# Selective attention: mask in the next turn, and average over heads by products with diagonal matrices

### What does this kernel compute?

```python
scores = jnp.einsum('bthd,bghd->bhtg', Q, K) / np.sqrt(DH)
scores = jnp.where(vision_mask[:, None, None, :], scores, -jnp.inf)
topv, topi = jax.lax.top_k(scores, K_TOP)                # K_TOP = 32
probs = jax.nn.softmax(topv, axis=-1)
attn = jnp.zeros_like(scores).at[bi, hi, ti, topi].set(probs)
attn_mean = attn.mean(axis=1)                            # over the 4 heads
V = x_vision @ Wv
c_t = jnp.einsum('btg,bgd->btd', attn_mean, V) * text_mask[..., None]
x = layernorm(x_text, g_norm_in, b_norm_in)
scale_in, shift_in = jnp.split(c_t @ W_film_in + b_film_in, 2, axis=-1)
x = x * (1.0 + mod_gate * scale_in) + mod_gate * shift_in
y = s4d(x, ...)                                          # long convolution, by products with Fourier matrices
scale_out, shift_out = jnp.split(c_t @ W_film_out + b_film_out, 2, axis=-1)
y = y * (1.0 + mod_gate * scale_out) + mod_gate * shift_out
xt = x_text + y
h = layernorm(xt, g_ffn, b_ffn)
xt = xt + jax.nn.gelu(h @ W1 + b1, approximate=False) @ W2 + b2
return layernorm(xt, g_norm_out, b_norm_out)
```

### What was edited?

The score tile becomes two, one for each parity of the batch. Masking, sum and reciprocal leave the turn in which the batch is T and are done one turn later, when it is F, after the input normalisation of the new T. VectorE no longer forms the mean. ScalarE writes, for each head and lane, the identity matrix scaled row by row by the reciprocal of the total (with the text mask and the 1/4), and TensorE adds four products of masked exponentials with these diagonal matrices, which gives the mean already transposed. VectorE adds the feed-forward sum ahead of the update of u, no longer behind it, and GpSimd's addition of the output bias stands behind the first scaling of rows, no longer ahead of it.

```diff
--- before.py
+++ after.py
@@ -2290,7 +2290,7 @@
     top = sb("top", [P, heads, LANES])
     best = sb("best", [P, heads, LANES, 8])
     total = sb("total", [P, heads, LANES])
-    mean = sb("mean", [P, LANES, NCTX])
+    shares = sb("shares", [P, heads, LANES, P])
     mean_t = sb("mean_t", [NCTX, LANES, P])
     c_t = sb("c_t", [P, DK, LANES, P])
 
@@ -2303,8 +2303,8 @@
     xl = [reused(2, [P, LANES, D]) for _ in range(2)]
     xt_base = [reused(2, [P, LANES, D]) for _ in range(2)]
     mods_in = reused(2, [P, LANES, 2 * D])
-    score = reused(2, [P, heads, LANES, NCTX])
-    rest = reused(2, [P, heads, LANES, NCTX])
+    score = [reused(2, [P, heads, LANES, NCTX]), sb("score1", [P, heads, LANES, NCTX])[:, :, :, :]]
+    rest = [reused(2, [P, heads, LANES, NCTX])] * 2
     y = reused(2, [P, LANES, D])
     xt = reused(2, [P, LANES, D])
     h = reused(2, [P, LANES, D])
@@ -2319,7 +2319,7 @@
     rows_ready, b1_psum, w1_ready = sig("rows_ready"), sig("b1_psum"), sig("w1_ready")
 
     once = ("ctx_copied", "kv_ready", "kv_copied", "xl_ready", "xl_t_psum", "xl_t_ready", "q_psum", "q_ready",
-            "scores_half", "scores_psum", "scores_kept", "struck", "exped", "mean_ready", "mean_t_psum", "mean_t_ready", "c_psum",
+            "scores_half", "scores_psum", "scores_kept", "struck", "exped", "total_ready", "shares_ready", "mean_t_psum", "mean_t_ready", "c_psum",
             "c_ready", "film_in_psum", "film_in_ready", "film_out_psum", "film_out_ready", "u_ready", "base_ready",
             "y_psum", "xt_made", "h_ready", "h_t_psum", "h_t_ready", "ffn_psum", "ffn_kept", "x_biased", "x_updated")
     twice = ("freq_psum", "spec_ready", "stats_a", "rstd_a", "stats_b", "rstd_b")
@@ -2363,11 +2363,11 @@
                     scale_rows(pool, chain, "a", 2 * i + 1)
                 if now:
                     i, p = now
+                    scale_rows(pool, chain, "b", 2 * i)
                     need(pool, "xl_ready", i)
                     pool.tensor_tensor(both_tiles(i), both_tiles(i),
                                        rows["b_norm_out"][:, :].unsqueeze(1).to_broadcast([P, LANES, D]),
                                        ALU.add).then_inc(sig("x_biased").sem, 1)
-                    scale_rows(pool, chain, "b", 2 * i)
                     scale_rows(pool, chain, "b", 2 * i + 1)
                 if F:
                     i, p = F
@@ -2438,38 +2438,29 @@
             def x_tile(i):
                 return lambda s: w.x_res[:, i * LANES + s, :]
 
-            def choose(i):
+            def choose(i, p):
                 lanes = [(hd, s) for hd in range(heads) for s in range(LANES)]
                 for turn in range(top_k // 8):
-                    src = score if turn == 0 else rest
+                    src = score[p] if turn == 0 else rest[p]
                     for hd, s in lanes:
                         ins = dve.max(best[:, hd, s, :], src[:, hd, s, :])
                     link(ins)
                     for hd, s in lanes:
-                        ins = dve.match_replace(rest[:, hd, s, :], best[:, hd, s, :], src[:, hd, s, :], STRUCK)
+                        ins = dve.match_replace(rest[p][:, hd, s, :], best[:, hd, s, :], src[:, hd, s, :], STRUCK)
                     link(ins)
                     if turn == 0:
                         link(dve.tensor_scalar(top[:, :, :], best[:, :, :, 0], -scale, None, ALU.mult))
                         dve.engine_nop().then_inc(sig("struck").sem, 1)
 
-            def average(i):
+            def average(i, p):
                 need(dve, "exped", i)
-                link(dve.scalar_tensor_tensor(score, rest, STRUCK, score, ALU.is_equal, ALU.mult))
-                link(dve.tensor_reduce(total[:, :, :], score, AX.X, ALU.add))
+                link(dve.scalar_tensor_tensor(score[p], rest[p], STRUCK, score[p], ALU.is_equal, ALU.mult))
+                link(dve.tensor_reduce(total[:, :, :], score[p], AX.X, ALU.add))
                 link(dve.reciprocal(total[:, :, :], total[:, :, :]))
                 link(dve.tensor_tensor(total[:, :, :], total[:, :, :],
                                        text[:, bass.ds(i * LANES, LANES)].unsqueeze(1)
                                        .to_broadcast([P, heads, LANES]), ALU.mult))
-                need(dve, "mean_t_psum", i - 1)
-                for s in range(LANES):
-                    ins = dve.tensor_scalar(mean[:, s, :], score[:, 0, s, :], total[:, 0, s:s + 1], None, ALU.mult)
-                link(ins)
-                for hd in range(1, heads):
-                    for s in range(LANES):
-                        ins = dve.scalar_tensor_tensor(mean[:, s, :], score[:, hd, s, :], total[:, hd, s:s + 1],
-                                                       mean[:, s, :], ALU.mult, ALU.add)
-                    link(ins)
-                dve.engine_nop().then_inc(sig("mean_ready").sem, 1)
+                dve.engine_nop().then_inc(sig("total_ready").sem, 1)
 
             def iteration(T, F, now):
                 chain.restart_always()
@@ -2508,6 +2499,8 @@
                         ins = dve.scalar_tensor_tensor(u_in[p][:, s, :], u_in[p][:, s, :], r[:, s:s + 1],
                                                        rows["b_norm_in"][:, :], ALU.mult, ALU.add)
                     link(ins)
+                if F:
+                    average(*F)
                 if now:
                     i, p = now
                     need(dve, "film_out_ready", i)
@@ -2520,8 +2513,9 @@
                 if T:
                     i, p = T
                     need(dve, "scores_psum", i)
+                    need(dve, "mean_t_psum", i - 2)
                     places = [P, 2, heads, NCTX]
-                    link(dve.tensor_tensor(score.rearrange("p (k h) l j -> p k (h l) j", k=2),
+                    link(dve.tensor_tensor(score[p].rearrange("p (k h) l j -> p k (h l) j", k=2),
                                            w.psum[:, 0:2, 0:4 * NCTX].rearrange("p k (x j) -> p k x j", j=NCTX),
                                            vision[:, i, :].unsqueeze(1).unsqueeze(1).to_broadcast(places), ALU.add))
                     dve.engine_nop().then_inc(sig("scores_kept").sem, 1)
@@ -2529,8 +2523,13 @@
                     i, p = now
                     normalise("b", 2 * i, lambda s: xt[:, s, :], h).then_inc(sig("h_ready").sem, 1)
                 if T:
-                    choose(T[0])
-                    average(T[0])
+                    choose(*T)
+                if now:
+                    i, p = now
+                    need(dve, "ffn_psum", i)
+                    link(dve.tensor_tensor(xt, w.psum[:, 4:6, 0:D], xt, ALU.add))
+                    dve.engine_nop().then_inc(sig("ffn_kept").sem, 1)
+                    stats("b", 2 * i + 1, lambda s: xt[:, s, :])
                 if F:
                     i, p = F
                     need(dve, "film_in_ready", i)
@@ -2539,10 +2538,6 @@
                     dve.engine_nop().then_inc(sig("u_ready").sem, 1)
                 if now:
                     i, p = now
-                    need(dve, "ffn_psum", i)
-                    link(dve.tensor_tensor(xt, w.psum[:, 4:6, 0:D], xt, ALU.add))
-                    dve.engine_nop().then_inc(sig("ffn_kept").sem, 1)
-                    stats("b", 2 * i + 1, lambda s: xt[:, s, :])
                     centre("b", lambda s: xt[:, s, :], y, "g_norm_out")
                     r = norms["b"][2]
                     need(dve, "rstd_b", 2 * i + 1)
@@ -2578,6 +2573,13 @@
                                    ACT.Copy).then_inc(sig("q_ready").sem, 1)
                 if F:
                     i, p = F
+                    need(act, "total_ready", i)
+                    need(act, "mean_t_psum", i - 1)
+                    for hd in range(heads):
+                        for s in range(LANES):
+                            ins = act.activation(shares[:, hd, s, :], w.ident[:, :], ACT.Copy,
+                                                 scale=total[:, hd, s:s + 1])
+                    ins.then_inc(sig("shares_ready").sem, 1)
                     need(act, "mean_t_psum", i)
                     act.activation(mean_t[:, :, :], w.psum[0:NCTX, 2, 0:LANES * P].rearrange(
                         "p (l t) -> p l t", t=P), ACT.Copy).then_inc(sig("mean_t_ready").sem, 1)
@@ -2608,7 +2610,7 @@
                     need(act, "struck", i)
                     for hd in range(heads):
                         for s in range(LANES):
-                            last = act.activation(score[:, hd, s, :], score[:, hd, s, :], ACT.Exp, scale=scale,
+                            last = act.activation(score[p][:, hd, s, :], score[p][:, hd, s, :], ACT.Exp, scale=scale,
                                                   bias=top[:, hd, s:s + 1])
                     last.then_inc(sig("exped").sem, 1)
                 if F:
@@ -2711,9 +2713,11 @@
                     if isinstance(i, int) and i == 0:
```

(6 more changed lines are left out.)

### Where does the old version spend its time?

One profiled execution on the slowest core, in us unless ns is written; L12 is line 12 of the kernel. 1 busy time (PEld: TensorE's weight loads), 2 busy tenths in 40 slices (PEclk: granted clock), 3 DMA queues, 4 the chain that ended last, 5 costly groups with the idle time before them and its releaser, 6 DMA issues. The chain is left out here.

```text
span 4634.9 us, 72082 instructions
## 1 busy us (share of the span) xinstructions
PE 4151.4 (90%) x23376; PEld 3267.9 (71%) x23376; DVE 3322.0 (72%) x7934; ACT 2232.4 (48%) x5314; POOL 529.9 (11%) x982
## 2 busy tenths in 40 slices
PE   7998988999699999999999999999985888888686
PEld 6876766777387877778777777777863665656555
DVE  6985667666677777777777677777767888876455
ACT  3545655555365565655555555565531232322332
POOL 1331010111500000000000000001142111111300
PEclk9998999999799999999999999999975999989699
DMA  3000000000000000000000000000020000000101
GB/s 93 0 0 37 0 1 0 0 0 0 18 3 2 4 2 4 1 2 4 2 4 2 4 1 2 4 2 2 1 72 1 1 1 0 0 1 0 40 0 36
DMA packets 33797, 40.58 MB, mean 9 GB/s; under 512 B 5550, under 2 KB 30006, under 8 KB 33466
## 3 DMA queue, kind: packets, MB, share of 16 engines
q1 hardware_dynamic: 32732, 37.03, 2.7%
q10 hardware_dynamic: 800, 0.33, 0.0%
HBM read 32.90 MB, written 4.19 MB: 8 GB/s over the span
## 5 line engine op out<-in xcount | busy, mean ns | idle before, releaser
L1739 ACT ACTIVATE global_prob_t_high<-psum 128x512 fp32r<-128x512 f32 x960 | 570.7, 601 | 588.9 <-PE psum L1853 588.9
L1647 DVE TENSOR_TENSOR global_prob_t_low<-psum,global_prob_t_high 128x512 fp32r<-128x512 f32 x960 | 657.2, 690 | 251.0 <-ACT global_prob_t_high L1739 237.0
L1653 DVE TENSOR_REDUCE global_top<-psum 128x1 f32<-128x480 f32 x1024 | 666.9, 658 | 110.8 <-PE psum L1813 106.3
L1811 PE MATMUL psum<-global_prob_t_high,global_v_low 128*128 128x512 f32 x960 | 455.6, 475 | 1.0
L1811 PE MATMUL psum<-global_k_high,global_q_low 128*128 128x480 f32 x1024 | 390.6, 381 | 17.4 <-ACT spare L1760 14.8
L1813 PE MATMUL psum<-global_k_high,global_q_high 128*128 128x480 f32 x1024 | 391.1, 382 | 0.0
L1812 PE MATMUL psum<-global_k_low,global_q_high 128*128 128x480 f32 x1024 | 388.9, 380 | 0.0
L1812 PE MATMUL psum<-global_prob_t_low,global_v_high 128*128 128x512 f32 x960 | 379.7, 396 | 0.0
L1813 PE MATMUL psum<-global_prob_t_high,global_v_high 128*128 128x512 f32 x960 | 379.6, 395 | 0.0
L1760 ACT ACTIVATE spare<-psum,global_bias 128x480 f32<-128x480 f32 x512 | 337.8, 664 | 16.5 <-DVE global_bias L1656 15.1
L1760 ACT ACTIVATE global_prob<-psum,global_bias 128x480 f32<-128x480 f32 x512 | 337.9, 663 | 1.2
(11 more groups left out here) (455 smaller groups left out, 8593.3 us busy)
## 6 DMA issues: line engine op xcount, KB each, us to landing
x_res<-in_x SPq DMA_DIRECT2D x8, 512.0 KB, 9.8
moe_we<-in_expert_t SPq DMA_DIRECT2D x8, 512.0 KB, 7.6
out<-x_res SPq DMA_DIRECT2D x4, 1024.0 KB, 8.5
cho_wqkv<-in_L_ffn_Wqkv SPq DMA_DIRECT2D x2, 1536.0 KB
self_ctx_t<-in_ctx_t SPq DMA_DIRECT2D x2, 1440.0 KB, 13.6
sel_w<-in_L_xattn_W SPq DMA_DIRECT2D x2, 1024.0 KB, 11.2
global_ctx_t<-in_ctx_t SPq DMA_DIRECT2D x1, 1440.0 KB
sel_ctx_t<-in_ctx_t SPq DMA_DIRECT2D x1, 1440.0 KB
```

The lines of the kernel that those rows point to most:

```text
L1647: dve.tensor_tensor(dst, psum, high.bitcast(F32), ALU.subtract).then_inc(ready.sem, 1)
L1653: ins = dve.tensor_reduce(top[:, c:c + 1], w.psum[:, c, 0:chunk], AX.X, ALU.max)
L1739: act.activation(dst, psum, ACT.Copy).then_inc(ready.sem, 1)
L1811: pe.matmul(to, lhs_low, rhs_high, start=start, stop=False)
```

### How long did it take before?

| what | value |
|---|---|
| median of three runs | 4632.93 us (4632.79 to 4633.71) |
| profiled execution, its time | 4636.67 us |
| its span | 4634.9 us |
| the stage's loop in the span | about 3550 to 4330 us |
| busy in 3900 to 4000 us | PE 84.0, DVE 79.4, ACT 32.4, POOL 14.7 us |
| granted TensorE clock in 3900 to 4000 us | 0.91 of full |
| VectorE, first product of the mean (L2465), 2 a turn | 280 ns each |
| VectorE, further products of the mean (L2469), 6 a turn | 341 ns each |
| VectorE's wait for the exponentials (L2457), 3700 to 4200 us | 29.5 us in 11 times |
| VectorE's wait for rstd before the output (L2551), the same stretch | 9.4 us in 11 times |
| VectorE's wait for the convolution (L2515), the same stretch | 21.6 us in 10 times |
| TensorE's wait for the normalised x (L2676), the same stretch | 26.6 us in 10 times |

### What happened to the run time?

Slower: a run takes 0.52% more time than it did.

The changed kernel took 4653.99 us (median of five runs, 4652.94 to 4664.45), the kernel before 4632.93 us: ratio 1.0052, 95% interval 1.0041 to 1.0064, slower by half a per cent. The changed kernel's runs fell on two levels, three near 4653 and two near 4664 us; the profiled execution is one of the longer ones (4664.45 us, span 4662.6 us), so its trace shows some 10 us more than the median does.

The account below looks back on a forecast made before the run. A new loop through VectorE, ScalarE and TensorE was taken to bound: 15.1 + 3.3 + 2.4 + 1.2 + 24.3 = 46.3 us, with hand-overs 46.5 against 46.7. Over 14 full turns about 3 us less: 4630 us, range 4606 to 4654.

Parts of the forecast that it names:

- a sum of one loop through three engines: Turn through VectorE, ScalarE and TensorE: 46.3 us, with hand-overs 46.5, against 46.7 before.
- stay within 0.2%: Whole kernel's time within 0.2% of before: chance 0.37, against 0.36 for faster and 0.27 for slower.
- the term for the diagonal products: On TensorE, eight products in place of two transposes of the mean: 1.2 us against 0.43.
- The path: Exponentials leave the TensorE-VectorE loop; the new loop runs from feed-forward sum through VectorE, ScalarE, TensorE to the next sum.
- TensorE's own order: TensorE's instructions in a turn need 44 to 45 us and do not bind.
- Up to the products: VectorE from feed-forward sum through input normalisation 15.1 us; masking, total and reciprocal 3.3; ScalarE's copies 2.4.
- Behind the products: From the end of the transposed mean to the end of the feed-forward sum: 24.3 us.
- The other side: TensorE's pause for shares halves the clock through FiLM products: 3.5 us a turn, about 4680 us; slower by over 0.2%, chance 0.27.

### Why was the prediction wrong?

The prediction said 4630 us, a little faster than before, from a sum of one loop through three engines, and held it likeliest, by a little, that the time would stay within 0.2%. The kernel took 4654 us, slower by 0.5%. The step that failed is the term for the diagonal products, put at 1.2 us, where they took 3.38 us on average: it left out that each is two instructions, and kept the half clock behind the new pause out of the sum, in a rival.

The main cause is TensorE's clock behind a new wait. Masking one turn later leaves the total, and ScalarE's eight scaled copies of the identity, to be made while TensorE, done with the scores, has nothing else in its order: it waits 2.9 us a turn. In the turn shown its granted clock is at half (0.50) when the copies are ready, and over 13 turns the diagonal products, the context rows and the FiLM products behind the wait took 11.30 us a turn where they need 8.30. With five products that nobody reads put into that wait they took 8.30 us in all 13 turns, and the kernel fell from 4654 to 4618 us, under the 4631 of the kernel before, run beside it, though the diagonal products started no earlier. So the slow clock is what turned a small gain into a loss.

Below, a turn of TensorE has three stretches: A, from the end of the feed-forward products to the start of the diagonal products (before: of the two transposes of the mean); B, from there to the feed-forward transposes; and C, from these to the end of the feed-forward products.

Point by point:

- The path. The prediction took the exponentials out of the loop and put in their place: feed-forward sum, VectorE up to the reciprocal, ScalarE's copies, diagonal products, and on to the next feed-forward sum. The waits of the trace after fit that loop: TensorE waits for the shares (29.0 us in 10 turns) and VectorE for the feed-forward sum, as foreseen (100.2 us in 10 turns). TensorE's own order was put at 44 to 45 us; with the diagonal products kept but not the deferral, a whole turn took 43.22 us, waits included, so that figure was too high.
- Up to the products it reckoned 15.1 + 3.3 + 2.4 = 20.8 us; the trace has 21.12 on average, 20.25 in most turns of one kind and 22.5 in those of the other: the loop's body holds two turns, and in every second one VectorE stands 2.5 us for no reason that the profile shows (12.4 us in 5 times), which the sum left out.
- The diagonal products were the term that was mis-sized: 1.2 us in the sum, 3.38 us on average in the trace. Even at full clock they took 1.98 us, as a float32 product is here two instructions and the eight make sixteen. The trace before had shown it: the 16 feed-forward products are a row of x32 with 7.07 us, 0.22 us for each instruction. In 12 of 13 turns they ran wholly or in part at half clock, 2.9 to 3.74 us. With the 0.3 us above, these 2.2 us are the difference between the 46.3 us of the sum and the 48.84 measured.
- Behind the products the sum used 24.3 us, and the trace after has 24.34. That agrees by luck: the number came from a turn of the kernel before whose clock was low too (at full clock it would be 22.7). The prediction noted that clock, 0.70, but only in its rival; so slow clock was in the sum for this stretch and not for the products ahead of it.
- The other side was named with its mechanism: half clock behind the pause, 3.5 us a turn, 4680 us. It came nearly so, 3.0 us a turn against full clock, but stood beside the sum as a rival. The trace before already had slow clock behind a pause. In one turn the normalised x came 3.5 us late, the granted clock behind that wait was 0.57, and the 16 instructions of the inverse transform took 5.70 us; in the one turn at full clock they took 3.72:

```profile
3967.96 1.12 PE L2676 MATMUL psum<-ident,spare 128*128 128x128 f32 x4 [3.50 <-DVEq L2489]
3971.63 5.70 PE L2690 MATMUL psum<-powers,sel_backward 128*128 128x256 f32 x16
...
3737.08 3.72 PE L2690 MATMUL psum<-powers,sel_backward 128*128 128x256 f32 x16 [0.16 <-DVE powers L2496]
```

```profile
3967.90:3977.20 9.30, 8.55 (x24) 6.55 (x24) 5.68 (x12) 0.98 (x2) 2.53 (x3) 0.57 0.00 1
3734.40:3742.00 7.60, 6.64 (x40) 5.04 (x40) 6.73 (x14) 0.98 (x2) 2.54 (x3) 1.00 0.00 0
```

- So TensorE's clock was low in the kernel before too, mostly in stretch A: from the transposes of the normalised x to the end of the scores it took 9.4 us a turn on average, against 7.8 in the turn at full clock, and VectorE waited 2.2 us a turn for the inverse transform in it. Behind the transposes of the mean it cost 0.5 us a turn. The change moved TensorE's longest pause to the head of stretch B, where the cost is 3.0 us.
- The balance with before, a turn: 1.71 us won in A, of which some may be clock given back there (the same part of A took 8.4 us a turn after the change); 1.57 us lost in B since eight products with what hangs on them take that much longer than two transposes at full clock; and 2.51 us lost in B as the clock cost 3.00 us there and 0.49 before. With 0.03 us won in C that is 2.34 us slower.

The Trainium skill (TensorE: Matmul & The Clock Gate, HAM oscillation — how this bites in real kernels) describes a loop in which each wait for data lets the clock fall, so that the next burst starts slow, every time round. The trace agrees in 12 of 13 turns: after waits of 2.3 to 3.7 us stretch B had 0.54 to 0.85 of the clock and took 9.6 us or more, where full clock gives 8.3; in the other turn the wait was 1.3 us and the clock stayed full.

The two parts of the change work against each other. Kept by itself, with the mean made by VectorE as before, the deferral took 4645.8 us, slower than before by 0.3%; kept by themselves, with masking and copies in the turn of the exponentials, the diagonal products took 4587.8 us, faster by 0.95%. There the copies are ready in the turn before, TensorE goes into the products without a pause, and VectorE still saves the mean. So it is not the products that made the kernel slower, but deferring what they wait for.

Not settled: why the slow stretch is 9.6 us in some turns and 13.5 in others, and why the changed kernel's runs fall on two levels 10 us apart. The kernel before was not run with its own waits filled: its clock was 0.93 in 3700 to 4200 us, against 0.90 in the changed kernel and 0.98 in the one with the wait filled, so part of the lead of the last over the kernel before may be clock that the kernel before could win as well. The order of the feed-forward addition and of GpSimd's work was not tried apart from the rest.

### What carries over to other kernels?

Before work is put off to a later turn, look at who waits for it there: a value that came early and free can become the last one to arrive at the fullest engine. Price a wait of TensorE with the work behind it, not by its own length; here 2.9 us of waiting cost 3.0 us more in what followed. Price a chain from turns of one clock, or else write the clock beside each term; and filling the wait with products that nobody reads is a quick test of whether the clock is to blame.

### What did the runs show of the hardware?

- Eight float32 products of a 128x120 tile with a 128x128 one are sixteen instructions and took 1.98 to 2.01 us at full clock and 3.74 at half; two transposes of the same shape took 0.43 us at full clock (kernel before) and 0.65 at half (deferral alone).
- Eight ScalarE copies of 128x128 with a scale for each partition took 2.44 us, 0.39 us each but overlapping, about as long as eight exponentials of 128x120 (2.39 us).
- With products that nobody reads ahead of it, what was left of the pause, up to 1.3 us, cost no clock: the diagonal products took 2.01 us in all 13 turns, and the granted clock was 1.00 in the turn shown. The unfilled pause of 3.6 us left it at 0.50 when work came back, and unfilled pauses of 2.3 to 2.5 us were followed by a stretch at 0.59 to 0.82 of the clock.
